# Signing two blocks at once, one group product and earlier warming in a sign convolution on eight cores

**Trace summary.** One profiled execution on the slowest core, in us unless ns is written; L12 is line 12 of the kernel. 1 busy time (PEld: TensorE's weight loads), 2 busy tenths in 40 slices (PEclk: granted clock), 3 DMA queues, 4 the chain that ended last, 5 costly groups with the idle time before them and its releaser, 6 DMA issues.

```text
span 127.3 us, 1633 instructions; the slowest of 8 cores (125.2 to 127.3 us)
## 1 busy us (share of the span) xinstructions
PE 60.8 (48%) x622; PEld 37.2 (29%) x622; DVE 72.0 (57%) x97; ACT 61.8 (49%) x67; POOL 20.7 (16%) x51
## 2 busy tenths in 40 slices
PE   0001000000110000169789999999999999992000
PEld 0001000000110000145336556565666666661000
DVE  0031000009900009984659999999999999995000
ACT  4031000009700009964599999999999991000000
POOL 3000000000000000000038776633312321000000
PEclk9999999999999999999999999999999999999555
DMA  4999988979989969899203699999999999999971
GB/s 129 350 299 293 371 278 293 448 278 355 371 278 371 340 209 305 305 334 309 99 3 124 241 392 378 319 347 391 368 334 341 346 319 380 344 355 333 343 256 50
DMA packets 6343, 38.11 MB, mean 299 GB/s; under 512 B 704, under 2 KB 1600, under 8 KB 5440
## 3 DMA queue, kind: packets, MB, share of 16 engines
q1 hardware_dynamic: 6336, 38.01, 88.4%
HBM read 19.14 MB, written 18.87 MB: 299 GB/s over the span
## 4 chain that ended last, share of the span: by engine, by line
DVE 45%; DMA 36%; issue 3%; another core or an unknown queue 3%; ACT 2%; SPq 1%; DVEq 0%; PE 0%; POOL 0%
DMA matrix_and_image<-x_pieces 36%; DVE matrix_and_image L211 29%; DVE sums L178 10%; DVE win_b L201 6%; ACT win_b L237 2%; SPq L164 1%; DVEq L70 0%; PE psum L277 0%; POOL win_a L254 0%; ACT scaled_totals L227 0%; DVEq L197 0%
## 5 line engine op out<-in xcount | busy, mean ns | idle before, releaser
L303 PE MATMUL psum<-win_a,sign_weights 128*64 128x384 fp8e4 x288 | 49.0, 328 | 0.8 <-DVE win_b L201 0.5
L303 PE MATMUL psum<-win_b,sign_weights 128*64 128x384 fp8e4 x288 | 49.0, 328 | 0.0
L178 DVE TENSOR_REDUCE sums<-matrix_and_image 128x1 f32<-128x3072 f32 (+3 forms) x11 | 20.5, 1895 | 42.6 <-DMA matrix_and_image<-x_pieces 42.6
L211 DVE TENSOR_TENSOR matrix_and_image<-psum,matrix_and_image 128x768 f32<-128x768 f32 (+1 forms) x53 | 44.0, 864 | 0.0
L222 ACT ACTIVATE psum<-matrix_and_image 128x3072 f32<-128x3072 f32 (+3 forms) x11 | 17.3, 1571 | 42.3 <-DMA matrix_and_image<-x_pieces 41.9
L237 ACT ACTIVATE win_b<-matrix_and_image,minus_mean 128x1536 fp8e4<-128x1536 f32 (+2 forms) x29 | 37.4, 1346 | 0.0
L303 PEld LDWEIGHTS psum<-win_a,sign_weights 128*64 128x64 bf16 x288 | 29.5, 109 | 19.4 <-DVE win_b L201 6.3
L273 PE MATMUL psum<-sums,matrix_and_image 128*128 128x2 f32 x18 | 4.6, 323 | 53.0 <-DVE sums L178 53.0
L303 PEld LDWEIGHTS psum<-win_b,sign_weights 128*64 128x64 bf16 x288 | 29.5, 109 | 0.0
L255 POOL COPY win_a<-win_b 32x384 int32<-32x384 int32 (+3 forms) x29 | 13.6, 467 | 80.6 <-ACT win_b L237 79.9
L273 PEld LDWEIGHTS psum<-sums,matrix_and_image 128*128 128x128 f32 x18 | 4.4, 287 | 54.3 <-DVE sums L178 43.5
(11 more groups left out here) (13 smaller groups left out, 3.0 us busy)
## 6 DMA issues: line engine op xcount, KB each, us to landing
matrix_and_image<-x_pieces SPq DMA_DIRECT2D x2, 6144.0 KB, 36.6
out_rows<-matrix_and_image SPq DMA_DIRECT2D x18, 384.0 KB, 4.3
out_rows<-matrix_and_image SPq DMA_DIRECT2D x8, 768.0 KB, 6.6
out_rows<-matrix_and_image SPq DMA_DIRECT2D x3, 1536.0 KB, 9.6
matrix_and_image<-x_pieces SPq DMA_DIRECT2D x3, 768.0 KB, 54.5
matrix_and_image<-x_pieces SPq DMA_DIRECT2D x1, 1600.0 KB, 7.5
matrix_and_image<-x_pieces SPq DMA_DIRECT2D x1, 1536.0 KB, 50.4
out_rows<-matrix_and_image SPq DMA_DIRECT2D x4, 192.0 KB, 4.9
```

What stands on the lines that cost most here:

```text
L178: nc.vector.tensor_reduce(total, part, AX.X, ALU.add).then_inc(dve_summed, 1)
L211: nc.vector.tensor_tensor(in_blocks[:, first:end], psum[:, bank:bank + end - first, 0:W], in_blocks[:, first:end], ALU.add).then_inc(added, 1)
L303: done = nc.tensor.matmul(psum[tile * TILE:(tile + 1) * TILE, k % BANKS, 0:W], sign_weights[:, at:at + TILE], window[:, start:start + W], ...
```

**Starting point.**

| | us |
|---|---|
| time, median of 3 runs | 128.05 (127.54 to 128.59) |
| span of the profiled execution, slowest core | 127.3 (cores 125.2 to 127.3) |
| loads on the chain that ended last | 1.65 to 47.60, then sums until 63.2 |
| first sign (ScalarE) | 63.93 |
| first convolution product | 65.60 |
| last add done (VectorE) | 115.84 |

**Reference program.**

```python
def _gn(v, G=16, eps=1e-5):
    g = v.reshape(B_, G, C_ // G, H_, W_)
    m = jnp.mean(g, axis=(2, 3, 4), keepdims=True)
    s = jnp.var(g, axis=(2, 3, 4), keepdims=True)
    return ((g - m) / jnp.sqrt(s + eps)).reshape(v.shape)
...
xb, wb = ste_sign(_gn(x)), ste_sign(W)      # the values are signs
x = x + conv_general_dilated(xb, wb, strides (1, 1), padding 1)
```

**Change tried.** Blocks 0 and 1 are signed by one instruction; the copies keep their own list (1, 1, 2, ...), and the row below block 0 is copied before block 1's three rows. TensorE waits only for the row below and the row above. The nine early group products become one, behind the ninth sum, with 18 columns of sums instead of an accumulation over pairs. The warming products ahead of it start behind the fourth sum, 16 of them in place of 17; the nine last ones stay.

```diff
-SIGNS = (1, 1) + (2,) * 7 + (4,) * 20
+SIGNS = (2,) * 8 + (4,) * 20
+COPIES = (1, 1) + SIGNS[1:]
...
-WARM = {5: 4, 6: 5, 7: 4, 8: 4}
+WARM = {3: 6, 4: 5, 6: 3, 7: 2}
...
-        scaled_totals = sbuf("scaled_totals", [128, 2 + 2 * LATE - WHOLE], F32)
+        scaled_totals = sbuf("scaled_totals", [128, 2 * len(loads) - WHOLE], F32)
...
             def copy_piece(i):
-                if i < DVE_ROWS:
-                    dve.wait_ge(signed, i + 1)
-                    nc.vector.tensor_copy(*rows(i)).then_inc(dve_rows, 1)
                 if i == 1:
                     dve.wait_ge(dve_rows, 1)
                     nc.vector.tensor_copy(*below(1)).then_inc(below_copied, 1)
-                elif i:
-                    dve.wait_ge(*rows_are_copied(i - 1))
+                if i < DVE_ROWS:
+                    dve.wait_ge(*is_signed(copies[i][0]))
+                    nc.vector.tensor_copy(*rows(i)).then_inc(dve_rows, 1)
+                if i > 1:
                     dve.wait_ge(*rows_are_copied(i))
...
-            for j in range(early):
+            for j, count in WARM.items():
                 pe.wait_ge(dve_summed, j + 1)
-                pe.wait_ge(act_summed, j + 1)
-                nc.tensor.matmul(early_total, group_matrix, sums[:, 2 * j:2 * j + 2], start=(j == 0), stop=(j == early - 1))
-                warm(WARM.get(j, 0))
+                warm(count)
+            pe.wait_ge(dve_summed, early)
+            pe.wait_ge(act_summed, early)
+            nc.tensor.matmul(early_totals, group_matrix, early_sums, start=True, stop=True)
...
                 for k in range(first, end):
-                    piece = next(i for i, (_, last) in enumerate(signs) if k < last)
-                    if k == signs[piece][0]:
-                        pe.wait_ge(*rows_are_copied(piece))
-                        if piece:
-                            one_block = signs[piece][1] - k == 1
-                            pe.wait_ge(pool_above, piece if one_block else piece + 1)
-                            pe.wait_ge(below_copied, piece)
                     if k == BLOCKS - 1:
                         pe.wait_ge(last_zeroed, 1)
-                    elif k + 1 == signs[piece][1]:
-                        pe.wait_ge(below_copied, piece + 1)
+                    elif k + 1 in copy_of_first:
+                        pe.wait_ge(below_copied, copy_of_first[k + 1])
+                    if k - 1 in sign_of_first:
+                        pe.wait_ge(pool_above, sign_of_first[k - 1] + 1)
```

More of the change, by code:

```diff
@@ L66, in build @@
     ACT, ALU, AX = mybir.ActivationFunctionType, mybir.AluOpType, mybir.AxisListType
-    dmas, loads, signs = spans(DMAS), spans(LOADS), spans(SIGNS)
+    dmas, loads, signs, copies = spans(DMAS), spans(LOADS), spans(SIGNS), spans(COPIES)
     adds, stores = spans(ADDS), spans(STORES)
@@ L88, in build @@
         image = matrix_and_image[:, GROUP_COLS:]
-        late_sums = sums[:, 2 * early:2 * len(loads) - WHOLE]
-        totals = psum[:, BANKS - 1, 0:2 + 2 * LATE - WHOLE]
-        early_total, late_totals = totals[:, 0:2], totals[:, 2:]
+        early_sums, late_sums = sums[:, 0:2 * early], sums[:, 2 * early:2 * len(loads) - WHOLE]
+        totals = psum[:, BANKS - 1, 0:2 * len(loads) - WHOLE]
+        early_totals, late_totals = totals[:, 0:2 * early], totals[:, 2 * early:]
         warm_bank = BANKS - 2
@@ L113, in build @@
         data = slice(LEFT_WORDS, PITCH_WORDS)
+        sign_of_first = {first: i for i, (first, _) in enumerate(signs)}
+        copy_of_first = {first: i for i, (first, _) in enumerate(copies)}
         act_whole, dve_whole = len(loads) - 2, len(loads) - 1
@@ L131, in act_part, with is_signed @@
             return image[:, first if j == act_whole else (first + end) // 2:end], sums[:, column:column + 1]
+        def is_signed(k):
+            return signed, next(s for s, (_, last) in enumerate(signs) if k < last) + 1
         def rows(i):
-            first, end = signs[i]
+            first, end = copies[i]
             return words_a[rows_012, first:end, data], words_b[rows_012, first:end, data]
@@ L205, in _ @@
             for g, (first, end) in enumerate(adds):
-                while piece < len(signs) and signs[piece][0] <= end + LEADS[g]:
+                while piece < len(copies) and copies[piece][0] <= end + LEADS[g]:
                     copy_piece(piece)
@@ L238, in _ @@
                                          ACT.Sign, bias=minus_mean[:], saturate=False).then_inc(signed, 1)
-                if i > POOL_ROWS:
-                    act.wait_ge(signed, i)
-                    nc.scalar.copy(*rows(i - 1)).then_inc(act_rows, 1)
+                if i >= POOL_ROWS:
+                    act.wait_ge(*is_signed(copies[i][0]))
+                    nc.scalar.copy(*rows(i)).then_inc(act_rows, 1)
         @block.gpsimd
@@ L252, in _ @@
                 pool.wait_ge(signed, i + 1)
-                if DVE_ROWS <= i < POOL_ROWS:
-                    nc.gpsimd.tensor_copy(*rows(i)).then_inc(pool_rows, 1)
+                if DVE_ROWS <= i + 1 < POOL_ROWS:
+                    nc.gpsimd.tensor_copy(*rows(i + 1)).then_inc(pool_rows, 1)
                 nc.gpsimd.tensor_copy(*above(i)).then_inc(pool_above, 1)
             pool.wait_ge(pool_above, len(signs))
-            pool.wait_ge(*rows_are_copied(len(signs) - 1))
+            pool.wait_ge(*rows_are_copied(len(copies) - 1))
             nc.gpsimd.memset(words_b[row_0, BLOCKS - 1:BLOCKS, data], 0).then_inc(last_zeroed, 1)
```

**Predicted.** The prediction took the DMA engines to bound the kernel once stores are under way, so that the stores' early start counts. Earlier signs and block 0 summed to 0.2 to 0.3 us gained, dropped waits adding little: 127.8 us, range 126.9 to 129.8.

**Outcome.** The edit cost 0.89% of the run time.

The changed kernel took 129.63 us (median of 22 runs, 127.89 to 130.85), the kernel before 128.13 us (median of 22, 127.23 to 128.96). The medians of all runs differ by 1.2%; the ratios in this document leave out executions in which one die was held back (half of the ten of the last experiment, the profiled one among them), and here it is 1.0089 (95% interval 1.0061 to 1.0117). The change made the kernel slower, by about 1%.

What follows compares the result with a forecast made beforehand.

Steps and rivals of the forecast that it cites:

- the chance of the clock falling: TensorE's granted clock falling in the new gap before the late product: one chance in four.
- the strongest way to the other side: Clock falls in the gap, nine last warming products take 4.2 us for 2.1; 129.7 us, one chance in four.
- its likeliest case: Whole kernel: 0.2 to 0.3 us gained, 127.8 us; within 1% given 0.67.
- the sum itself: Whole change: 0.2 to 0.3 us gained, within the spread of the runs.
- The prediction's reasons against a fall: Gap before the late product: a product in the middle and gaps below 2 us on either side.
- Where the early warming ends: TensorE before the late product: warming ends near 59.5 rather than 62.4, nearly idle for 3.7 us.
- The price of a fallen clock: Ahead of the convolution: nine products take 4.2 us for 2.1, first stores 1.8 us late or more.
- The gain of the rest: Signing blocks 0 and 1 together, row below copied first: block 1 and later signs gain about 0.2 us; sum 0.2 to 0.3.
- For block 0 the prediction allowed: Start of block 0's convolution: gains at most 0.1 to 0.2 us.
- That block 0 would be held by the warming queue, not by its copies: Block 0's start: copies ready some 0.3 us before 65.48, but warming products end at 65.55.
- That the stores bound the second half: Once stores are under way DMA engines bound the kernel; last add done 11 us before the last store lands.

Runs made afterwards that it cites:

- the last experiment: Changed kernel with 6, 8, 8, 9 and 4 early warming products behind sums 4, 5, 7, 8 and 9, not 6, 5, 3, 2; ratio 0.994 to the kernel before.

**Why the prediction was wrong.**

**The main cause.** The new counts of warming products leave TensorE thinly used in the 6 us before the late group product (busy for 1.79 us of them on the slowest core, 5.17 in the kernel before); its granted clock falls from 1.00 to 0.50 ahead of the convolution, and nine warming products that stand in the queue in front of block 0 take up to 4.00 us instead of 2.10. On the median core the first add starts 2.0 us later than before, counted from the start of the last sum (5.83 against 3.84 us). With the old counts put back in the changed kernel the nine took 2.10 us on all cores and the ratio to the kernel before was 0.995 (0.992 to 0.998); with the new counts alone in the kernel before it was 1.017 (1.010 to 1.023); the whole change measured 1.0089 (1.0061 to 1.0117).

**The step that failed: the chance of the clock falling.** The prediction named this very mechanism as the strongest way to the other side, with 129.7 us, but gave it one chance in four, and its likeliest case, 127.8 us, put the cost of the clock at nothing. It happened: the measured median was 129.63 us. That this lies inside the stated range comes from the range taking that case in; the sum itself had a gain of 0.2 to 0.3 us, and the change lost about 1.1 us (0.89% of 128.13). The prediction's reasons against a fall were that a group product stood in the middle of the gap and that the idle pieces on either side were below 2 us. On the changed kernel's slowest core those pieces were 1.66 and 1.33 us, with a product of 0.37 us between, and the clock fell near 60.2 us, when the second had barely begun; it fell on all eight cores, on two of which the first piece was 2.08 us long. Even four more warming products (1.04 us of work) put into the gap saved it on one core of eight. So 2 us was no safe bound for an idle piece, and the product in the middle did not prevent the fall. In the kernel before TensorE was busy for all of 56 to 62 us on the slowest core, in the changed one for less than half of each 2 us from 54 to 60. The runs don't separate the share of busy time from the length of the longest idle piece: the kernels that kept the clock on every core (the kernel before, the old counts put back, 35 dense products) had both more work in that stretch and shorter pieces (1.22 us at most). The Trainium skill, "TensorE: Matmul & The Clock Gate", section "A second HAM failure mode: psum-queue depth-cycling", tells of a kernel whose short idle pieces between groups of products, coming often, made the clock go down and up; by that this case's trace agrees, with no single idle piece over 1.66 us on that core behind the first warm products.

**Where the early warming ends was read rightly.** The prediction had it end near 59.5 us, 3.7 us ahead of the late product. It ended at 58.15 on the slowest core, in an execution whose loads came earlier, and that is 3.36 us ahead of the late product there. So the size of the gap was known; what it does to the clock was misjudged. The earlier start also raised the clock earlier: the five products behind the fifth sum took 1.35 us, mostly at full speed already, and the groups of three and two behind them 0.82 and 0.61 us, against 1.44 and 1.01 us on a core that stayed at the low clock (new counts in the kernel before). A count of products that fills a stretch at the low clock fills little more than half of it at the high one.

**The price of a fallen clock was sized well.** Expected were 4.2 us for the nine and first stores 1.8 us late or more; measured 3.38 to 4.00 us, and first adds 1.2 to 2.4 us late by core. The ratios with the new and with the old counts, 1.0089 and 0.995, lie 1.4% apart, which is about 1.8 us (an estimate from two comparisons); the prediction's two cases, 129.7 and 127.8, lie 1.9 us apart.

**The gain of the rest.** Signing blocks 0 and 1 at once, with the row below copied first, was to bring 0.2 to 0.3 us. With the clock kept up (old warming put back) the first add starts 0.15 us earlier and the last add ends 0.17 us earlier than before; the whole time is lower by 0.5% (0.2 to 0.8%), which is 0.2 to 1.0 us. The direction was right; the trace shows a little less than the 0.2 us at the lower end, what more the time may have gained isn't explained by it, and which of the parts (one sign, fewer waits, one product) brings what was not tried apart. For block 0 the prediction allowed 0.1 to 0.2 us, though the warming queue ended only 0.05 us ahead of it; its first product came 0.06 us earlier. That block 0 would be held by the warming queue, not by its copies, also held: in that kernel the copy of the row below ended at 64.35, the products in front at about 64.5, and block 0 began at 64.50.

**That the stores bound the second half,** so that only the start of the first ones counts, holds in part: in the profiled executions the last add came 1.6 us later than before, but the span ended only 0.1 us later, so the stores caught up. The execution was the shortest of 22, though, and with the new warming alone 0.7 us was left at the end; how much of a late start the stores win back in a typical execution was not measured. With three last warming products in place of nine the first add started 1.45 us and the last one ended 0.95 us earlier than in the changed kernel, and yet the ratio was 1.0092 (1.0051 to 1.0132), no better; why is open.

**What to carry to other kernels.**

In this kernel warming products are a matter of a filled stretch up to the real work, not of a total: 17 behind one another kept the clock on every core, 16 spread out lost it on every core, 20 with the idle time behind the eighth sum left open lost it on seven of eight, and 35 without long holes kept it. When such products are moved earlier, count them again at the full clock, since they finish in little more than half the time and leave a hole behind themselves. And filler queued in front of the critical product gets nearly twice as long with a lost clock (4.00 us for 2.10); a shorter queue takes that delay away, but then the first blocks run at the low clock.

**What the runs showed of the hardware.**

- Cutting the queue from nine to three did not bring the time back: the clock then stayed at 0.50 until 69 us on one core and block followed block every 0.96 us, where VectorE otherwise adds two in 1.00 us.
- The recorded clock reads 1.00 until the first event of an execution, whatever the real speed: in every kernel whose warming starts with six products these took 2.72 us, about 0.45 us each, with the column at 1.00, and in the kernel before the first four took 1.87 us, the last four 1.02 us, both at 1.00. On one core of the kernel with only the new warming it read 1.00 from 56 to 69 us while the nine took 4.00 us. The spacing of equal products is the surer sign. The Trainium skill, "TensorE: Matmul & The Clock Gate", section "Seeing it yourself", warns that the clock's events in a trace are not always reliable; that core agrees.
- The moment of the fall differs by core and execution: with four products more in the gap it lay at 58.5 to 59.0 us on three cores, at 61.2 to 63.2 on four, and never came on one.
